# An output stage in 18 units on six PSUM banks, and a first weight transfer in two parts

**Profile.** One profiled execution on the slowest core, in us unless ns is written; L12 is line 12 of the kernel. 1 busy time (PEld: TensorE's weight loads), 2 busy tenths in 40 slices (PEclk: granted clock), 3 DMA queues, 4 the chain that ended last, 5 costly groups with the idle time before them and its releaser, 6 DMA issues.

```text
span 568.8 us, 13397 instructions
## 1 busy us (share of the span) xinstructions
PE 527.0 (93%) x4056; PEld 495.9 (87%) x4056; DVE 459.7 (81%) x1866; ACT 442.3 (78%) x1387; POOL 326.5 (57%) x568
## 2 busy tenths in 40 slices
PE   5699999999999999999999999999999999877860
PEld 4488999999999999999999999999999999767650
DVE  2568888888888888888888888888888888643796
ACT  3577888888888888888888888888888887732486
POOL 1236666656656566565556656665666656630685
PEclk9899999999999999999999999999999999977995
DMA  5102110111111111111111111001111100000133
GB/s 185 37 21 65 39 39 26 25 38 37 37 37 37 37 37 37 37 37 37 37 37 31 33 37 36 21 26 37 37 37 37 39 30 20 11 0 1 37 129 131
DMA packets 21196, 23.40 MB, mean 41 GB/s; under 512 B 2353, under 2 KB 18738, under 8 KB 21042
## 3 DMA queue, kind: packets, MB, share of 16 engines
q1 hardware_dynamic: 21170, 23.08, 13.4%
HBM read 18.88 MB, written 4.19 MB: 41 GB/s over the span
## 4 chain that ended last, share of the span: by engine, by line
PE 85%; DVE 4%; ACT 4%; POOL 4%; issue 2%; DMA 1%; POOLq 0%; DVEq 0%; ACTq 0%
PE gate_banks L367 14%; PE bank L361 8%; PE bank L362 8%; PE bank L363 8%; PE bank L615 5%; PE bank L573 4%; PE gate_banks L593 4%; PE banks L484 3%; PE banks L441 3%; PE bank L410 3%; PE bank L417 3%; PE banks L433 3%; PE banks L492 3%; PE bank L634 2%; PE banks L452 2%; PE bank L372 2%
## 5 line engine op out<-in xcount | busy, mean ns | idle before, releaser
L367 PE MATMUL gate_banks<-state,gate_u 128*128 128x64 f32 x768 | 103.0, 271 | 2.9 <-DVE state L1179 2.1
L367 PEld LDWEIGHTS gate_banks<-state,gate_u 128*128 128x128 f32 x768 | 98.4, 195 | 4.4 <-DVE state L1179 2.6
L1596 POOL TENSOR_TENSOR x_lo<-x1T,x_hi 128x256 fp32r<-128x256 f32 x32 | 23.5, 734 | 45.3 <-ACT x1T L825 45.3
L1139 DVE TENSOR_SCALAR x<-bank,mv,rstd 128x128 f32<-128x128 f32 x128 | 43.6, 401 | 2.0 <-POOL rstd L1585 2.0
L361 PE MATMUL bank<-sw_hi,x_lo 128*128 128x512 f32 x96 | 41.2, 429 | 1.6 <-issue 1.6
L1608 POOL TENSOR_TENSOR x_lo<-x2T_all,x_hi 128x256 fp32r<-128x256 f32 x32 | 23.5, 733 | 31.8 <-ACT x_hi L851 31.8
L1646 POOL TENSOR_TENSOR x_mlp_b<-x_mlp,wts 128x256 f32<-128x256 f32 x32 | 20.3, 634 | 35.5 <-DVE bank L1359 35.5
L361 PE MATMUL bank<-n_hi,sw_lo 128*128 128x256 f32 x128 | 38.7, 302 | 0.2 <-ACT hidden L799 0.2
L362 PE MATMUL bank<-sw_lo,x_hi 128*128 128x512 f32 x96 | 38.4, 400 | 0.0
L363 PE MATMUL bank<-sw_hi,x_hi 128*128 128x512 f32 x96 | 38.2, 398 | 0.0
L912 ACT ACTIVATE cand<-gate_banks,gate_b 128x64 f32<-128x64 f32 x32 | 10.0, 314 | 34.6 <-PE gate_banks L367 34.6
(11 more groups left out here) (197 smaller groups left out, 1957.4 us busy)
## 6 DMA issues: line engine op xcount, KB each, us to landing
xT<-x_cols SPq DMA_DIRECT2D x32, 128.0 KB, 2.1
x_attn<-x_rows SPq DMA_DIRECT2D x32, 128.0 KB, 2.1
x_mlp<-x_rows SPq DMA_DIRECT2D x32, 128.0 KB, 2.1
ctxT<-ctx_cols SPq DMA_DIRECT2D x32, 128.0 KB, 2.1
out<-x_all SPq DMA_DIRECT2D x16, 256.0 KB, 2.0
wts<-weights SPq DMA_DIRECT2D x1, 1285.0 KB, 7.9
wts<-weights SPq DMA_DIRECT2D x1, 448.0 KB, 3.6
con<-consts SPq DMA_DIRECT2D x1, 320.0 KB, 5.2
```

What stands on the lines that cost most here:

```text
L367: return pe.matmul(gate(g, k), gate_u[:, g, :], state[:], start=False, stop=True, skip_group_check=True)
L1139: ins = dve.tensor_scalar(dst[:, t, :], src[t] if isinstance(src, list) else src[:, t, :], mv[n][:, t, 0:1], rstd[n][:, t:t + 1], ALU.subt ...
L1596: pool.tensor_tensor(x1_lo[:], x1T[:], x1_hi[:].bitcast(F32), ALU.subtract).then_inc(x1lo_p, 1)
```

**Timings so far.**

| What | Before |
|---|---|
| Median of three runs (lowest, highest) | 569.39 us (568.7, 570.42) |
| The profiled execution's own time | 570.55 us |
| Its span in the profile | 568.8 us |
| Mean granted TensorE clock | 0.97 |
| TensorE busy (share of the span) | 527.0 us (93%) |
| VectorE busy | 459.7 us (81%) |
| ScalarE busy | 442.3 us (78%) |
| GpSimd busy | 326.5 us (57%) |

**Task.**

```python
x = _layernorm(x + attn_ref(x, ...))      # random-feature causal attention, then an MLP
x = _layernorm(x + xattn_ref(x, ctx))     # retention against ctx, with a decay mask
x = _layernorm(x + ffn_ref(x, ...))

# ffn_ref: the 8192 tokens are read as T=32 steps of B=64 sequences (.., 128 features)
def step(c, xt):
    ft = sigmoid(xt @ wf.T + c @ uf.T + bf)
    it = sigmoid(xt @ wi.T + c @ ui.T + bi)
    gt = tanh(xt @ wc.T + c @ uc.T + bc)
    return ft * c + it * gt, None
c_final, _ = scan(step, c0, x)            # here 128 steps of 64 rows
h = tanh(einsum('tbi,oi->tbo', x, wo) + c_final @ uo.T + bo)
```

**Patch.** The output stage has 18 units: two of two tiles, fourteen of four and two of two. It uses six PSUM banks and four Tanh buffers. The projections of units 0 to 4 stand behind the last recurrence step. Unit 0 takes its state term from one matmul with the state itself, the others as before. VectorE adds the whole residual; GpSimd takes the power and the bias of the norm; VectorE scales one tile in every second unit of four, none in unit 0 and one in units 1, 16 and 17, ScalarE the rest. The last state is written twice into `state2` by its own instruction. The first weight transfer is cut in two with the first block's input between, and the preparation of weights is moved to other places in the orders of the engines. Loops cover three blocks a trip on all engines, with longer unrolled ends; the order inside a looped block is the same. Waits that others imply are left out.

```diff
+UNITS = [(0, 2), (2, 2)] + [(t, GT) for t in range(GT, TILES - GT, GT)] + [(TILES - 4, 2), (TILES - 2, 2)]
+ON_DVE = [0, 1] + [n % 2 for n in range(len(UNITS) - 4)] + [1, 1]
-        e_h = sb("e_h", [P, 2, GT * D])
+        e_h = sb("e_h", [P, 4, GT * D])
-        OUT_Z = bank[3:7]
+        OUT_Z = bank[3:8] + [bank[2]]
...
             # SyncE
-            sp.dma_start(wts[:, 0:FRONT_COLS], weights[:, 0:FRONT_COLS]).then_inc(front_in, 16)
+            load_omega()        # wts[:, 0:3 * D]: aq_T, ak_T, omega_T
+            load_xT(0)
+            load_front()        # wts[:, 3 * D:7 * D]: av_T, ao, aq, ak
+            load_consts()
+            load_weights()
...
             # TensorE, in step0_gates to step2_gates of the last block and behind them
-                if last_block(b):
-                    tokens_part(0)
-            pe.wait_ge(bo_in, 16)
-            pe.matmul(bank[2][:, 0:D], ones_row[:], bo_row[:], start=True, stop=False)
-            pe.wait_ge(f_st2, 2)
-            pe.matmul(bank[2][:, 0:D], state2[:].rearrange("p a b -> p (a b)"), out_u[:],
-                      start=False, stop=True).then_inc(f_add_mm, 1)
-            tokens_part(3)
+            step3_gates(31)
+            tokens0()           # two tiles, and bo_row to both by ones_row
+            tokens1()
+            tokens2()
+            tokens3()
+            tokens4()
+            out_bias_row()
+            state_direct()      # wait state3_v; OUT_Z[0] += state2 @ out_u, f_z += 1
+            state_sum()
...
-            for g in range(4):
-                state_part(g)
-            for g in range(4, NG):
-                tokens_part(g)
-                state_part(g)
+            for n in range(1, 5):
+                state_part(n)
+            for n in range(5, len(UNITS)):
+                if n >= 6:
+                    pe.wait_ge(f_tanh, n - 5)
+                tokens(n)
+                state_part(n)
...
             # ScalarE
+            for n in range(len(UNITS)):
+                tanh(n)         # waits f_z, and f_s of unit n - 4
+                if n >= 3:
+                    scale(n - 3)
...
             # VectorE
+            for n in range(len(UNITS)):
+                residual(n)     # all tiles of the unit
+                if n >= 1:
+                    moments(n - 1)
+                if n >= 3:
+                    scaled(n - 3)
+                summed(n)
...
             # GpSimd
-                residual(g, g % 2)
+                pool.tensor_tensor(e_ve[:, r], e_mv[:, r, 1], ln_eps[:, 1, 0:k], ALU.add).then_inc(f_ve, 1)
+                pool.tensor_tensor(e_nm[:, r], zeros[:, 0:k], e_mv[:, r, 0], ALU.subtract)
+                pool.wait_ge(f_ve, n + 1)
+                pool.tensor_tensor(e_rs[:, r], e_ve[:, r], minus_half[:, 0:k], ALU.pow).then_inc(f_rs, 1)
+                pool.wait_ge(f_rs, n + 1)
+                pool.tensor_tensor(e_nb[:, r], e_nm[:, r], e_rs[:, r], ALU.mult).then_inc(f_nb, 1)
```

More of the change, by code:

```diff
@@ L326, in _ @@
-            for i in range(1, 4):
-                body(i)
[L328 to L341, removed]
+                load_x_attn(i - 2)
@@ new lines, in _ @@
+            load_ctx(22)
+            load_x_mlp(23)
+            load_xT(25)
+            load_x_attn(24)
+            load_ctx(23)
+            load_x_mlp(24)
+            load_xT(26)
+            load_x_attn(25)
+            load_ctx(24)
+            load_x_mlp(25)
+            load_xT(27)
+            load_x_attn(26)
+            load_ctx(25)
+            load_x_mlp(26)
+            load_xT(28)
+            load_x_attn(27)
+            load_ctx(26)
+            load_x_mlp(27)
+            load_xT(29)
@@ new lines, in _, with store @@
+            load_x_attn(28)
+            load_ctx(27)
+            load_x_mlp(28)
+            load_xT(30)
+            load_x_attn(29)
+            load_ctx(28)
+            load_x_mlp(29)
+            load_xT(31)
+            load_x_attn(30)
+            load_ctx(29)
+            load_x_mlp(30)
+            load_x_attn(31)
+            load_ctx(30)
+            load_x_mlp(31)
+            load_ctx(31)
+            def store(n):
+                t0, k = UNITS[n]
+                if ON_DVE[n]:
+                    sp.wait_ge(f_o, sum(1 for m in ON_DVE[:n + 1] if m))
+                sp.wait_ge(f_oa, n + 1)
+                at = t0 % GT * D
+                sp.dma_start(out[t0 // GT, :, at:at + k * D], x2_all[:, t0 * D:(t0 + k) * D]).then_inc(stored[n % 2], 16)
@@ L342, in _ @@
+            for n in range(len(UNITS)):
+                store(n)
             for odd in range(2):
-                sp.wait_ge(stored[odd], 16 * (NG // 2))
+                sp.wait_ge(stored[odd], 16 * len(UNITS[odd::2]))
         @block.tensor
         def _(pe):
[L349 to L355, removed]
@@ L380, in beta_part, with tokens0, tokens1, tokens2 @@
                 mm.then_inc(beta_mm, 1)
[L382 to L390, removed]
+            def tokens0():
+                pe.wait_ge(bo_in, 16)
+                tokens(0)
+                pe.matmul(tiles(OUT_Z[0], 0), ones_row[:], each_tile(bo_row[:], 0), start=False, stop=False, skip_group_check=True)
+            def tokens1():
+                tokens(1)
+            def tokens2():
+                tokens(2)
+            def tokens3():
+                tokens(3)
+            def tokens4():
+                tokens(4)
+            def out_bias_row():
+                pe.wait_ge(bo_in, 16)
+                pe.matmul(bank[2][:, 0:D], ones_row[:], bo_row[:], start=True, stop=False)
+            def state_direct():
+                pe.wait_ge(state3_v, NB)
+                pe.matmul(tiles(OUT_Z[0], 0), state2[:].rearrange("p a b -> p (a b)"), each_tile(out_u[:], 0),
+                          start=False, stop=True, skip_group_check=True).then_inc(f_z, 1)
+            def state_sum():
+                pe.matmul(bank[2][:, 0:D], state2[:].rearrange("p a b -> p (a b)"), out_u[:], start=False, stop=True).then_inc(f_add_mm, 1)
             def step1_cand(b):
@@ new lines, in _ @@
+            gates_of_x(1)
+            step0_cand(1)
+            step0_gates(1)
+            second_layer1(3)
+            pe.wait_ge(bias1_v, 6)
+            turn_features0(5)
+            retention_scores(2)
+            turn_u(4)
+            with pe.Fori(6, 25, 3) as i:
+                for n in range(3):
+                    body(i + n)
+            step1_cand(22)
+            step1_gates(22)
+            turn_features1(26)
+            retention_output(23)
+            keys(24)
+            attention_scores0(26)
@@ L1038, in _ @@
-            for i in range(31, NB + 6):
-                body(i)
-            def last(g, n, scaled):
-                act.wait_ge(f_z, g + 1)
-                if scaled:
-                    act.wait_ge(f_nb, g - 2)
-                if scaled or g >= 2:
-                    act.wait_ge(f_s, g - 1)
-                    act.wait_ge(f_sp, g - 1)
-                act.activation(e_h[:, n % 2, :], OUT_Z[n][:], ACT.Tanh).then_inc(f_tanh, 1)
-                if scaled:
-                    scale(g - 3, (n - 3) % 4)
@@ L1065, in _ @@
-            for g in range(NG - 3, NG):
-                act.wait_ge(f_nb, g + 1)
-                scale(g, g % 4)
+                tanh_in1(i - 6)
+                tanh_forget1(i - 6)
+                keep_keys(i - 4)
+                keep_rv(i - 4)
+                relu01(i - 3)
+                tanh_cand2(i - 6)
+                tanh_in2(i - 6)
+                tanh_forget2(i - 6)
+                x1_high(i - 4)
+                keep_x1T(i - 4)
+                keep_values0(i - 1)
+                squares0(i - 1)
@@ new lines, in _ @@
+            x_high(1)
+            features0_k(0)
+            features1_q(0)
+            features1_k(0)
+            keep_features0(0)
+            keep_features1(0)
+            keep_values0(1)
+            squares0(1)
+            squares1(1)
+            keep_values1(1)
+            features0_q(1)
+            x_high(2)
+            features0_k(1)
+            features1_q(1)
+            features1_k(1)
+            keep_features0(1)
+            rk_high()
+            rq_high()
+            gate_w_high()
@@ new lines, in _ @@
+            n_high(0)
+            keep_features1(1)
+            relu01(0)
+            keep_values0(2)
+            squares0(2)
+            relu23(0)
+            ctx_high(0)
+            squares1(2)
+            keep_values1(2)
+            features0_q(2)
+            x_high(3)
+            features0_k(2)
+            features1_q(2)
+            features1_k(2)
+            keep_features0(2)
+            n_high(1)
+            keep_features1(2)
+            keep_keys(0)
+            keep_rv(0)
@@ new lines, in _ @@
+            relu01(1)
+            x1_high(0)
+            keep_x1T(0)
+            keep_values0(3)
+            squares0(3)
+            relu23(1)
+            ctx_high(1)
+            squares1(3)
+            keep_values1(3)
+            features0_q(3)
+            x_high(4)
```

(546 more changed lines are left out.)

1711 lines of the change are left out of this document (1199 added, 512 removed).

**Forecast.** TensorE was taken to bound the main stage, loop body unchanged. Slow steps, the rest of the Tanh delay, steady state, tail and start: 569.4 + 1.3 + 1.7 - 2.5 - 1.5 - 1.0 = 567.4 us, range 563.5 to 572.0.

**After the run.** The edit cost 1.2% of the run time.

The changed kernel takes 579.07 us (median of four runs, 576.9 to 579.93), the kernel before 569.9 us beside it: a ratio of 1.0117, with a 95% interval of 1.0071 to 1.0163. It is slower, by 9.2 us between the medians and 6.7 us by the ratio, and outside the predicted range. The kernel before spreads by some 6 us from one execution to another (568.7 to 574.8 us in all that were timed), so the ratio with its interval says more than two medians of four. The profiled execution took 578.45 us, its span is 576.7 us, 7.9 us longer than that of before.

A forecast was written before the change was run, and what follows sets the result against it.

The forecast's parts named there:

- Ramp: At the start: the split transfer and weight preparation taken off the second block's path would save some 1.0 us.
- split first transfer: At the start: counted together with the moved weight preparation as a gain of some 1.0 us, without its own size.
- Steps and queue: End of recurrence: two steps turn slow, 1.3 us; with projections queued behind, first Tanh starts about 3 us later.
- the term for the queue: Behind the last step: sixteen projection tiles ahead of the state's matmul take about 5.5 us, roughly 1.2 us of it hidden.
- The case named for the slow side: At the join: TensorE slow through the queue, state's matmul 3 us later still, steady stage 2.1 us per group: 573 us.
- the likeliest case: Whole kernel: 567.4 us, with the first Tanh about 3 us later than before.
- Output stage: After the join: steady state saves some 2.5 us and two-tile units at the end about 1.5 us.
- the steady stage: Output stage: 14 units save some 2.5 us, with GpSimd freed of the residual and more banks decoupling TensorE.
- the tail: End of output stage: units of two tiles shorten the last chain and last store by about 1.5 us.
- From the last state to the first Tanh: At the join: rounding of the sum into halves goes, yet the first Tanh should still start about 3 us later.

**Why the prediction was wrong.**

The prediction was 567.4 us, faster by 2 us; measured were 579.07 us, slower by a ratio of 1.0117. Main cause: two places where instructions were put into a fixed order, neither of them in the output stage's own loop. One is the preparation of late weights at the start, the other the queue of projections behind the last step of the recurrence. With the late weights' preparation alone put back the ratio to the kernel before fell to 1.0035, with the projections alone put into the gaps of the last steps to 0.9971, with both to 0.9892. So the two cost about 13 us, and what is left of the change is worth some 6 us.

- **Ramp: wrong in its sign.** The prediction counted 1.0 us of gain from a split first transfer and from preparing late weights off the path of the second block. It looked at where the preparation had stood, on the chain, and not at what it stood ahead of now. It was moved to just ahead of the first normalised `u`, behind a wait for ScalarE, and TensorE waited 3.77 us there. `u` reached it 2.84 us later than before, and behind that wait TensorE ran at a granted clock of 0.51 for 6 us, where it had 1.00 before. Every block from 0 to 30 was 4.3 to 4.5 us late, read from GpSimd's reciprocal root of each block's second norm. With the preparation put back alone, block 0 was late by 0.31 us. The part of the thought that held is small: the second block's first bias of the features came at 24.72 instead of 25.80 us, and that 1.1 us was lost again 5 us later.
- **Steps and queue: right mechanism, wrong size.** The prediction foresaw that steps without projections between them fall back to 1.55 us of gate matmuls and that the queue delays the first Tanh; it put 1.3 us for two slow steps and 1.7 us for the first Tanh behind them, 3 us in all. Measured were 1.95 us, since three steps fell back and not two, and 4.29 us, 6.2 us in all. What failed is the term for the queue, 5.5 us for sixteen tiles with a recovery of the clock in it. The 34 matmul instructions of the queue took 8.2 us (530.71 to 538.90 us): the projections alone 7.0 us, since TensorE stayed at 1.2 GHz until 538 us, and a bias that the term left out 1.15 us. With 24 matmuls more, that kept TensorE at work in the gaps, the same queue took 4.4 us and the kernel became faster by about 6.4 us. More work in less time at the same places leaves the clock as the cause of that part. The place in the queue cost the rest: from block 31's marker to the first Tanh it was 26.11 us in the changed kernel, 20.97 us with the 24 matmuls more, and 17.54 us with the projections in the gaps alone. The Trainium skill, page "TensorE: Matmul & The Clock Gate", section "Loop structure matters more than you think", says: "Whether your matmuls stay warm is determined by **your loop nest**". Its example is a wait for DMA; here the gaps are those of a serial chain, and the steps' gate matmuls, 0.90 us with and 1.55 us without projections in the gaps, agree.
- **The case named for the slow side** was the right one in kind, a TensorE that stays slow through the whole queue, and it priced that delay at 3 us more than the likeliest case, which is what came (6.2 against 3.0 us). It tied it to a slow steady stage, which did not come, and knew nothing of the ramp.
- **The block ahead of the last: not foreseen.** Block 31's marker came 1.31 us later after block 30's than before. In the kernel before a step of block 30 found TensorE at full clock (0.88 us for its gates), in the changed kernel at half (1.54 us), in the same order of instructions. With the preparation put back alone it was 0.88 us. With the projections also put into the last block's gaps it was 1.54 us, though the two kernels have the same instructions up to that step. So it isn't the order; what decides it is left open.
- **Output stage: right in the sum, in part by luck.** Foreseen were 2.5 us in the steady stage and 1.5 us in the tail, 4.0 us; from the first Tanh to the end 4.12 us were gained (40.84 to 36.72 us). The 48 tiles of the steady stage gained 2.87 us (23.26 instead of 26.13 us), near the forecast. From the Tanh of the last four tiles to the end it was only 0.7 us (8.34 instead of 9.06 us), half of what was foreseen, and another 0.5 us came from the first twelve tiles (5.12 instead of 5.65 us), which the sum did not name. What share the residual on VectorE, the bias on GpSimd, the banks and the short units have in it was not tried.
- **From the last state to the first Tanh.** The prediction had the rounding of the sum gone from this way, and no more than a softening of the delay from it. With both losses taken out, neither the rounding nor a projection stands there, and the first Tanh started 0.78 us behind the last state, against 3.74 us before. This and the stage behind it (36.25 instead of 40.84 us) gain 7.6 us; 2.0 us are lost ahead of the last state, most of it the 1.3 us of the block ahead of the last.
- **The split first transfer** gained nothing visible: the first projection started at 8.59 instead of 8.24 us. Its second part was there at about 6.0 us, and ScalarE's first piece of preparation waited for that. It was not tried alone.

**What to carry to other kernels.**

In an engine's fixed order a piece of preparation costs what stands behind it: look for its new neighbours' consumers, not only for the path that it leaves. In a serial chain with short matmuls, try filler in the gaps for the chain's sake as well as for the filler's. Here independent matmuls fitted into the gaps, the steps came 2.11 us apart instead of 2.77 us, and the clock was 1.00; the same matmuls behind the chain ran at 0.50 and delayed what waited for them. When a change has many parts, cut the trace into stretches at instructions that both kernels have (start, loop, last blocks, end of the recurrence, output stage) before looking for a cause: here one part gained 4 us and hid behind losses of 12 us. And compare a forecast term by term: a sum that comes out near can hide terms that missed.

**What the runs showed of the hardware.**

TensorE was busy without a gap from 529.2 to 538 us in the changed kernel (8.80 of 8.80 us) and was granted 0.50 for all of it, behind steps in whose gaps it idled. In the kernel before it was busy without a gap from 513.2 us, at 0.50 at first, and ran at 1.00 from 518 to 524.2 us. The granted clock also goes with the time of an execution of one kernel: the kernel before took 568.81 us at a mean clock of 0.974 and 574.76 us at 0.959.

GpSimd's addition of the norm's epsilon took 0.20 or 0.21 us in 17 of the 18 units of the kernel after, and 0.77 us in the one where it began just ahead of VectorE's residual add:

```profile
544.23 0.77 POOL L3077 TENSOR_TENSOR e_ve<-e_mv,ln_eps 128x2 f32<-128x2 f32 x1
544.27 0.67 DVE L2740 TENSOR_TENSOR x_all<-x_all,e_h 128x512 f32<-128x512 f32 x1
...
546.60 0.20 POOL L3077 TENSOR_TENSOR e_ve<-e_mv,ln_eps 128x4 f32<-128x4 f32 x1
```

In the kernel before, GpSimd's own part of the residual took 0.45 us at 556.33 us, where it began ahead of VectorE's (which then took 0.73 instead of 0.56 us), and 0.80 us at 560.72 us, where it began 0.07 us behind it. The Trainium skill, page "GPSIMD Engine Reference", section "1. Specifications", names contention with VectorE's instructions that have two inputs in SBUF. These rows, all with two inputs in SBUF, agree.
